# Laying out SBUF anew in a DLRM kernel, with TensorE's operands at multiples of 1024 bytes

## The diff under test

The SBUF tensors are declared in another order: first the small ones (`ident`, row ids, `ident_r`, `ones`, `w3_sb`, `b2_sb`, `y`) and a filler `rest` of 96 bytes per partition, then the one-hot buffers, the tables, the weights, `x1` and its parts, `h2`, `h2_sum`, `featT`, and last `emb`, `gram` and the ids. The sizes of all the tensors behind the filler are multiples of 1024 bytes per partition, so each begins at a multiple of 1024. `h2_part` is gone: the weighted block is written over `h2[:, 0, :]`, from which it is made, on ScalarE in groups 0 to 5 and on VectorE in group 6.

```diff
--- before.py
+++ after.py
@@ -178,36 +178,16 @@
 
             return ctx2.enter_context(nc.sbuf_tensor(name, shape, fp32))
 
-        ids_all = sb("ids_all", [128, N_TILES, N_GATHERED], i32)
-        ids_by_table = sb("ids_by_table", [128, N_ONEHOT, GCOLS], i32)
-        emb = sb("emb", [128, EMB_SLOTS, PER_BANK, DIM])
-        featT = sb("featT", [128, SLOTS * GMM * HALVES, FEATURES, PER_HALF])
-        gram = sb("gram", [GRAM_ROWS, SLOTS, PER_HALF, PAIR_G, GMM])
-        with ExitStack() as ctx2:
-            last_gram = under("last_gram", [PAIR_G, PAIR_G, TILE])
-        table_high = sb("table_high", [OH_PARTS, N_ONEHOT, OH_ROWS * DIM], fp32r)
-        table_raw, table_low = over("table", [OH_PARTS, N_ONEHOT, OH_ROWS * DIM])
+
+        ident = sb("ident", [128, 128])
         row_id_int = sb("row_id_int", [128, OH_ROWS], i32)
         row_id = sb("row_id", [128, OH_ROWS])
         ident_r = sb("ident_r", [N_ONEHOT, N_ONEHOT], fp32r)
-        x1 = sb("x1", [128, KT1, GCOLS])
-
-        with nc.sbuf_tensor("ids_cast", [N_ONEHOT, GCOLS], fp32r) as ids_cast:
-            pass
-        x1_high = sb("x1_high", [128, KT1, GCOLS], fp32r)
-        x1_low = sb("x1_low", [128, KT1, GCOLS], fp32r)
-        h2 = sb("h2", [128, M2, GCOLS])
-        h2_part = sb("h2_part", [128, GCOLS])
-        h2_sum = sb("h2_sum", [128, GCOLS])
         ones = sb("ones", [128, 1])
-        y = sb("y", [128, N_TILES])
-        w1_high = sb("w1_high", [128, KT1, HIDDEN1], fp32r)
-        w1_raw, w1_low = over("w1", [128, KT1, HIDDEN1])
-        w2_high = sb("w2_high", [128, M1, HIDDEN2], fp32r)
-        w2_raw, w2_low = over("w2", [128, M1, HIDDEN2])
         w3_sb = sb("w3_sb", [128, M2])
         b2_sb = sb("b2_sb", [128, M2])
-        ident = sb("ident", [128, 128])
+        y = sb("y", [128, N_TILES])
+        sb("rest", [128, 24])
 
         onehot_own = sb("onehot_own", [128, SHARED, OH_ROWS, GCOLS], fp32r)
         with ExitStack() as ctx3:
@@ -215,6 +195,27 @@
             h1_low = ctx3.enter_context(nc.sbuf_tensor("h1_low", [128, M1, GCOLS], fp32r))
         onehot_shared = sb("onehot_shared", [128, OH_ROWS, GCOLS], fp32r)
         onehots = [onehot_own[:, k, :, :] for k in range(SHARED)] + [onehot_shared[:, :, :]]
+        with ExitStack() as ctx2:
+            last_gram = under("last_gram", [PAIR_G, PAIR_G, TILE])
+        table_high = sb("table_high", [OH_PARTS, N_ONEHOT, OH_ROWS * DIM], fp32r)
+        table_raw, table_low = over("table", [OH_PARTS, N_ONEHOT, OH_ROWS * DIM])
+        w1_high = sb("w1_high", [128, KT1, HIDDEN1], fp32r)
+        w1_raw, w1_low = over("w1", [128, KT1, HIDDEN1])
+        w2_high = sb("w2_high", [128, M1, HIDDEN2], fp32r)
+        w2_raw, w2_low = over("w2", [128, M1, HIDDEN2])
+        x1 = sb("x1", [128, KT1, GCOLS])
+        x1_high = sb("x1_high", [128, KT1, GCOLS], fp32r)
+        x1_low = sb("x1_low", [128, KT1, GCOLS], fp32r)
+
+        with nc.sbuf_tensor("ids_cast", [N_ONEHOT, GCOLS], fp32r) as ids_cast:
+            pass
+        h2 = sb("h2", [128, M2, GCOLS])
+        h2_sum = sb("h2_sum", [128, GCOLS])
+        featT = sb("featT", [128, SLOTS * GMM * HALVES, FEATURES, PER_HALF])
+        emb = sb("emb", [128, EMB_SLOTS, PER_BANK, DIM])
+        gram = sb("gram", [GRAM_ROWS, SLOTS, PER_HALF, PAIR_G, GMM])
+        ids_by_table = sb("ids_by_table", [128, N_ONEHOT, GCOLS], i32)
+        ids_all = sb("ids_all", [128, N_TILES, N_GATHERED], i32)
 
         ps_t = [pb(f"ps_t{i}", [128, PER_BANK * TILE]) for i in range(2)]
         ps_p = [pb(f"ps_p{i}", [128, PER_PAIR * GCOLS]) for i in range(2)]
@@ -801,7 +802,7 @@
 
                 dve.wait_ge(h2_scaled, u + 1)
                 dve.wait_ge(y_made, u)
-                nc.vector.scalar_tensor_tensor(h2_sum[:, :], h2[:, 1, :], w3_sb[:, 1:2], h2_part[:, :],
+                nc.vector.scalar_tensor_tensor(h2_sum[:, :], h2[:, 1, :], w3_sb[:, 1:2], h2[:, 0, :],
                                                op0=ALU.mult, op1=ALU.add).then_inc(h2_summed, 1)
 
             def split_late_table(n):
@@ -892,7 +893,7 @@
                 nc.vector.tensor_scalar(h2[:, m, :], h_bank(m), b2_sb[:, m:m + 1], 0.0, op0=ALU.add, op1=ALU.max)\
                     .then_inc(h2_copied, 1)
             dve.wait_ge(h2_copied, M2 * LAST)
-            nc.vector.tensor_scalar(h2_part[:, :], h2[:, 0, :], w3_sb[:, 0:1], None, op0=ALU.mult)\
+            nc.vector.tensor_scalar(h2[:, 0, :], h2[:, 0, :], w3_sb[:, 0:1], None, op0=ALU.mult)\
                 .then_inc(h2_scaled, 1)
             sum_h2(LAST - 1)
             split_last_x1(0, tile_cols(0), slice(0, PAIR_KT))
@@ -1027,7 +1028,7 @@
                     nc.scalar.activation(h2[:, m, :], h_bank(m), ACT.Relu, bias=b2_sb[:, m:m + 1])\
                         .then_inc(h2_copied, 1)
                 act.wait_ge(h2_copied, M2 * (u + 1))
-                nc.scalar.activation(h2_part[:, :], h2[:, 0, :], ACT.Copy, scale=w3_sb[:, 0:1]).then_inc(h2_scaled, 1)
+                nc.scalar.activation(h2[:, 0, :], h2[:, 0, :], ACT.Copy, scale=w3_sb[:, 0:1]).then_inc(h2_scaled, 1)
 
             def copy_scores(u):
                 act.wait_ge(y_made, u + 1)
```

## The program it belongs to

```python
e = jnp.stack([tbl_0[ids[:, 0]], ..., tbl_25[ids[:, 25]]], axis=1)      # [2048, 26, 128]
combined = jnp.concatenate([dense[:, None, :], e], axis=1)              # 27 features
interactions = jnp.einsum('bfd,bgd->bfg', combined, combined)
z = interactions[:, iu, ju]                                             # 351 pairs above the diagonal
h = jnp.concatenate([z, dense], axis=1)                                 # 479 columns
h = jnp.maximum(h @ W_top1 + b_top1, 0.0)                               # 512
h = jnp.maximum(h @ W_top2 + b_top2, 0.0)                               # 256
y = h @ W_top3                                                          # 1
```

## The kernel as it stood

| | us |
|---|---|
| median of three executions | 353.52 (352.24 to 354.02) |
| profiled execution, its own time | 352.23 |
| span of the profiled execution | 350.4 |
| TensorE matmul busy | 324.2 (93%) |
| TensorE weight load busy | 311.2 (89%) |
| VectorE busy | 246.7 (70%) |
| ScalarE busy | 140.1 (40%) |
| GpSimd busy | 247.6 (71%) |

### Its profile

The page is one execution under the profiler, slowest core; times in us unless marked ns, Lnnn a source line. Parts: engine busy times, 40 slices in busy tenths (PEclk is TensorE's granted clock), DMA queues, the critical chain, the costliest instruction groups (busy, mean ns, idle before and its releaser), DMA issues.

```text
span 350.4 us, 9992 instructions
## 1 busy us (share of the span) xinstructions
PE 324.2 (93%) x4346; PEld 311.2 (89%) x4346; DVE 246.7 (70%) x214; ACT 140.1 (40%) x278; POOL 247.6 (71%) x269
## 2 busy tenths in 40 slices
PE   6968899998999989998999989998999989999577
PEld 5857898988999989988999989998999989999576
DVE  7799979973798557973499547984499636943432
ACT  2578765462423332352414423243413424243312
POOL 5777777777777777777777777777777777777220
PEclk9999999999999999999999999999999999999699
DMA  5999555544446435444355444364354444324110
GB/s 180 239 257 305 201 95 110 141 161 93 90 107 199 101 77 103 134 159 94 72 118 163 135 88 95 98 204 94 71 109 128 164 91 103 97 54 94 34 24 2
DMA packets 59906, 42.78 MB, mean 122 GB/s; under 512 B 47437, under 2 KB 52168, under 8 KB 59863
## 3 DMA queue, kind: packets, MB, share of 16 engines
q1 hardware_dynamic: 50514, 24.99, 27.4%
q0 software_dynamic: 8560, 16.97, 19.9%
q10 hardware_dynamic: 789, 0.18, 0.3%
HBM read 36.72 MB, written 5.20 MB: 120 GB/s over the span
## 4 chain that ended last, share of the span: by engine, by line
PE 44%; POOL 31%; issue 13%; DMA 9%; SPq 2%; ACT 1%; DVE 1%; ACTq 0%; DVEq 0%; POOLq 0%
POOL emb L469 31%; PE ps_p L517 26%; PE gram_banks L559 7%; DMA emb<-in_tbl_dram,ids_all 4%; PE ps_t L533 3%; DMA table_raw<-in_tbl_dram 3%; SPq L385 2%; PE ps_m L592 2%; PE ps_m L590 2%; PE ps_m L591 2%; DMA x<-last_gram 1%; PE gram_banks L570 1%; DVE last_gram L776 1%; ACT featT L935 0%; PE ps_m L490 0%
## 5 line engine op out<-in xcount | busy, mean ns | idle before, releaser
L469 POOL DMA_INDIRECT emb<-in_tbl_dram,ids_all x256 | 243.0, 949 | 79.5 <-issue 73.8
L760 DVE TENSOR_TENSOR onehot_own<-ids_by_table,ps_m 128x2048 fp32r<-128x2048 int32 x49 | 110.3, 2281 | 19.3 <-PE ps_p L517 17.0
L517 PE MATMUL ps_p<-onehot_own,table_high 125*128 125x256 f32 x432 | 105.9, 287 | 4.0 <-issue 1.7
L517 PE MATMUL ps_p<-onehot_own,table_low 125*128 125x256 f32 x432 | 102.9, 279 | 0.0
L517 PEld LDWEIGHTS ps_p<-onehot_own,table_high 125*128 125x128 f32 x432 | 81.2, 188 | 5.6 <-issue 2.3
L517 PEld LDWEIGHTS ps_p<-onehot_own,table_low 125*128 125x128 f32 x432 | 81.3, 188 | 0.0
L935 ACT ACTIVATE featT<-ps_p 128x512 f32<-128x512 f32 x40 | 26.3, 659 | 76.1 <-PE ps_p L517 76.1
L760 DVE TENSOR_TENSOR onehot_shared<-ids_by_table,ps_m 128x2048 fp32r<-128x2048 int32 x21 | 47.9, 2281 | 10.9 <-ACT h L1027 10.9
L559 PEld LDWEIGHTS gram_banks<-featT 128*52 128x52 f32 x1920 | 48.8, 128 | 4.3 <-issue 3.2
L559 PE MATMUL gram_banks<-featT 128*52 128x52 f32 x1920 | 50.6, 213 | 1.5 <-ACT featT L935 0.8
L517 PE MATMUL ps_p<-onehot_shared,table_high 125*128 125x256 f32 x192 | 47.0, 285 | 1.9 <-issue 1.8
(11 more groups left out here) (86 smaller groups left out, 373.6 us busy)
## 6 DMA issues: line engine op xcount, KB each, us to landing
ids_by_table<-in_ids_t_dram SPq DMA_DIRECT2D x7, 896.0 KB
gram_dram<-gram SPq DMA_DIRECT2D x60, 84.5 KB
table_raw<-in_tbl_dram SPq DMA_DIRECT2D x10, 448.0 KB
emb<-in_tbl_dram,ids_all POOLq DMA_INDIRECT x256
ids_by_table<-in_ids_t_dram SPq DMA_DIRECT2D x7, 384.0 KB, 3.8
w_raw<-in_W_top_dram SPq DMA_DIRECT2D x1, 1024.0 KB, 22.8
x<-in_dense_t_dram SPq DMA_DIRECT2D x7, 128.0 KB
x<-gram_dram SPq DMA_DIRECT2D x7, 78.0 KB
```

Source lines behind the costliest of these rows:

```text
L469: pool.indirect_dma_start(out=emb[:, slot, k, :], out_offset=None, in_=tables[GATHERED_TABLES[f]][:, :], in_offset=bass.IndirectOffsetOnAx ...
L517: last = nc.tensor.matmul(onehot_rows(q, i, 1), part[:, table, dims], rows[:, k, :], start=(k == 0 and part is table_high), stop=(k == OH_ ...
L760: nc.vector.tensor_tensor(onehots[onehot_place(q, i)], ids_at.unsqueeze(1).to_broadcast(shape), rows_at.unsqueeze(2).to_broadcast(shape), ...
```

## Measured

Run time went up by 0.67%.

| | before | after |
|---|---|---|
| median of 19 executions each, us | 352.24 | 354.66 |
| ratio to before, 95% interval | | 1.0067 (1.0051 to 1.0082) |
| span of the profiled execution, us | 350.4 | 352.9 |
| start of the last gather, us | 323.1 | 325.3 |
| from there to the end, us | 27.3 | 27.6 |

The kernel became 0.67% slower. (A ratio is estimated from all the executions of a pair, so it can differ by up to 0.2% from the quotient of the two medians.) Of the 2.5 us between the two spans, 2.2 us are there when the last gather starts. The tails are hardly comparable: before, TensorE's granted clock fell to 0.73 in part of it (323.2 to 331.0 us), after, it was 1.00 throughout.

What follows compares the result with a forecast made beforehand. Gathers on GpSimd, with TensorE nearly as full, bound the kernel up to the last gather, then a 27 us tail. Terms sum to -0.2 us, perhaps as much again: 353.52 - 0.3 gives 353.2 us, 8 in 10 between 349.5 and 356.5.

Steps and rivals of the forecast that it cites:

- The two streams: Up to the last gather: GpSimd's gathers, every 1.24 us, and TensorE's products run almost unbroken; only addresses change.
- where TensorE holds GpSimd up: Gathers that wait for TensorE, 4.0 us in all: perhaps as much gain again as the summed -0.2 us.
- the mirror image: Large products 0.01 us less each: GpSimd caps it at 4 us, tail 1.5 us shorter, about 348.5 us; faster: chance 0.24.
- Alignment gives the layers the one-hot products' cadence: 576 layer products gain 0.001 us each, 0.6 us, mostly hidden behind gathers; the tail's 96 gain 0.1 us.
- The in-place weighting of the second-layer block costs nothing: Seven times, the weighted block's write is replaced by one of the same size and order, at no cost.
- The other side: TensorE's 1850 large products, 0.003 us more each, add 6 us; past 3 us slack, about 356.5 us; slower: chance 0.22.

## Afterwards

### Why the prediction was wrong: the gathers were not untouched

All the kernels side by side. Offsets are in bytes behind a multiple of 1024; "step" is the mean distance between starts of one-hot products. The large subtraction is VectorE's `x1_low` = `x1` - `x1_high` (128x768, 0.96 us), one in each of seven groups; "met" counts those during which a gather was held up, with the time that this added. In two kernels an added VectorE operation starts it some 0.6 us later. The kernel in the order of before also weights the block in place, as the kernel after does.

| kernel | tables / one-hots | step, ns | met, us added | last gather, us | ratio to before |
|---|---|---|---|---|---|
| before | 128 / 928 | 116.8 | 1, 0.72 | 323.1 | 1 |
| after | 0 / 0 | 119.6 | 7, 3.30 | 325.3 | 1.0067 (1.0051 to 1.0082) |
| after, subtraction 0.6 us later | 0 / 0 | 119.7 | 3, 1.06 | 323.2 | 1.0016 (1.0000 to 1.0031) |
| before, subtraction 0.6 us later | 128 / 928 | 116.9 | 6, 3.27 | 325.7 | 1.0112 (1.0074 to 1.0149) |
| after, all 128 bytes further | 128 / 128 | 119.9 | 7, 2.77 | 324.8 | 1.0091 (1.0063 to 1.0120) |
| after, one-hots at 928 | 0 / 928 | 117.9 | 5, 0.40 | 322.6 | 1.0017 (0.9992 to 1.0043) |
| order of before, one-hots at 128 | 128 / 128 | 119.8 | 7, 2.43 | 324.5 | 1.0061 (1.0039 to 1.0084) |
| after, one-hots at 800 | 0 / 800 | 117.4 | 3, 0.32 | 322.5 | 1.0012 (0.9987 to 1.0037) |

**Main cause.** The change put one-hot buffers and tables at the same offset within 1024 bytes. TensorE's products then start every 119.6 ns instead of 116.8. That alone costs little: with this slow step kept and the large subtraction started 0.6 us later, the kernel took 352.53 us, 1.0016 times the time of before (1.0000 to 1.0031). What costs is that the slower products shift that subtraction against GpSimd's gathers. 160 one-hot products in a group at 2.8 ns are 0.45 us (an estimate), and in the group near 117 us the subtraction started 0.78 us behind a gather instead of 0.33. Counted against the same gather, the shift of the seven groups has a median of 0.6 us (-0.2 to 0.9); it is 0.5 us in both other layouts with equal offsets, and 0.1 to 0.2 us in the new order with the one-hot buffers alone moved to 928 or 800. At the new distance, in all seven groups instead of one, the next gather starts early enough in the subtraction to be held, and stands still until it ends. These gathers took up to 1.59 us instead of 0.944, together 2.6 us more than before (3.30 for 0.72; a smaller sum held gathers for 0.3 us less), and the last gather moved by 2.2 of the 2.5 us of the span. The gaps between gathers did not change (255 of about 0.305 us, 77.7 us in both), so nothing but the longer gathers can have moved it. The other way round, in the old layout with its step of 116.9 ns, starting the subtraction 0.6 us later made it hold a gather in six groups (3.27 us) and moved the last gather by 2.6 us.

**The two streams: "the change touches no instruction of either", so the gathers keep their pace.** This is the step that failed. It took a gather's 0.944 us as fixed and looked only at what a gather waits for ahead of its start, so the sum has no term for longer gathers; they cost 2.3 us. The row had a maximum of 1,664 ns, and that was the mechanism, met once. The wait hides in the duration, so no list of waits shows it. That the gathers pace the kernel was right, and more so than the step said: it read 4.0 us of waits for TensorE, by which a free TensorE could bring the last gather forward, but these were 13 gaps of 0.305 us, as long as all the others. A faster TensorE could have brought it forward by nothing, so the gain put down to places "where TensorE holds GpSimd up" had no source, nor had the 4 us that the mirror image would have gained there. (A gather started every 1.25 us, 0.944 and 0.305, not every 1.24.)

**Alignment gives the layers the one-hot products' cadence, 0.001 us less each.** Wrong in sign. All these products went to about 0.120 us: layer 1 from 118.8 to 119.8 ns, layer 2 from 116.3 to 119.7 and the one-hot products from 116.8 to 119.6. The step read two close cadences as if the smaller one belonged to alignment, and looked only at where the weights lie: the one-hot products of before had their tables at 128 and their moving data at 928. With both at 128 the products were as slow (119.9 ns) as with both at 0.

**The in-place weighting of the second-layer block costs nothing.** Nothing contradicts it: two kernels that weight it in place, with the one-hot buffers moved to 928 and to 800 bytes, took 1.0017 and 1.0012 times the time of before, and neither interval excludes 1. It was not run alone.

**The other side: operands that begin at the same offset meet, 0.003 us more for each product.** The effect and its size were right (2.8 ns measured). Its path to the end was not: it had 6 us more work for TensorE (1850 products at 0.003 us are 5.5) use up 3 us of slack, and the kernel end at 356.5 us. TensorE did have the room: with the slow products kept and the subtraction moved, it idled 5 us more ahead of the products of layer 1 (6.4 us for 1.4), and the kernel still took 352.53 us. The loss went through VectorE and GpSimd, so that the time fell between the forecast and this one is no support for this path.

**What holds a gather up.** The subtraction reads both inputs from SBUF. An added VectorE operation of 0.69 us with one input in SBUF and one in PSUM, met by a gather 0.48 us into it, left that gather at 0.94 us. The smaller sum with two inputs in SBUF (`h2_sum`, 0.48 us) did lengthen gathers, to 1.17 us in the kernel before. There is a small effect the other way, where the two start nearly together, as here in the kernel before:

```profile
316.87 1.00 DVE L782 TENSOR_TENSOR x_low<-x,x_high 128x768 fp32r<-128x768 f32 x1 [2.44 <-issue]
316.88 0.94 POOL L469 DMA_INDIRECT emb<-in_tbl_dram,ids_all  x1 [0.30 <-issue]
```

In four such meetings, with the gather's start from 21 ns ahead of the subtraction's to 16 ns behind it, the gather kept its 0.94 us and the subtraction took 0.968 to 1.004 us instead of 0.958.

The Trainium skill states this rule (SBUF — State Buffer, "Who interferes with whom"): a VectorE instruction with two SBUF inputs contends with a GpSimd instruction that reads SBUF, and the later one waits for the end of the first. Where the gather comes second, the trace agrees: every gather that was held ends 0.81 to 0.82 us behind the subtraction's end, whenever it started. Where the gather comes first it does not, and the measurement decides: near 117 us of the kernel before the subtraction starts 0.33 us into a gather and takes its usual 0.96 us, so the gather held it up no longer by then. That it is the gather's reading of its indices, in its first 0.13 us, is inferred from those numbers and was not tried.

**What stays open.** Why equal offsets slow TensorE. The same page of the Trainium skill, in the same section, calls TensorE's read port for the moving data and the one for weights independent; here the step depends on where the two stand to each other, so the measurement decides against full independence of the two reads, without showing what they share. Nor is 1024 shown to be the period: a tensor's pieces of weights lie 512 bytes apart, so with the tensors at equal offsets only every second piece starts at the offset of its moving data, and yet all steps shown were 120 ns. A period of 512 bytes, or a divisor of it, fits as well. The distance is not all either: 800 bytes gave 116.8 ns with the tables at 128 and 117.4 with them at 0, and 928 bytes gave 117.9 ns for one-hot products but 118.8 for layer 1 in the kernel before. Finally, the shift of the subtraction was measured and not derived: the estimate of 0.45 us a group stands beside measured shifts of -0.2 to 0.9 us.

### What to carry to other kernels

When one engine issues a steady train of gathers, look at the longest of them as well as the median, and find what VectorE ran while it lasted; a VectorE operation with two SBUF inputs can cost that train most of its own length (up to 0.76 us of 0.96 here), depending on its phase. A gap that the profile puts down to another engine is a wait only if it is longer than the other gaps. A change of a few nanoseconds in another engine can move that phase in every group, so test with a small shift of the suspect before a gain or a loss is put down to the thing that was changed. For these products, multiples of 1024 bytes were no gain; weights and moving data did better at different offsets.

### What the runs showed of the hardware that was not expected

- One-hot products of 256 fp32r columns with new weights each start every 119.6 to 119.9 ns when the tensors of weights and moving data have the same offset within 1024 bytes (three layouts), and every 116.8 to 117.9 ns at distances of 800 or 928 bytes, at a granted clock of 1.00.
- Gathers that started 77 to 781 ns behind the start of the 0.96 us subtraction were held and ended 0.81 to 0.82 us behind its end; the two that started 10 and 16 ns behind it took 0.94 us, and the subtraction took 1.00 us instead. None started between 16 and 77 ns.
- Adding seven 0.69 us operations to VectorE made the kernel 2.1 us faster (354.66 to 352.53 us, in two series in which the kernel before took 352.24 and 352.14 us).
